# Attention's second head: key projections one row forward, low parts ahead of minima, weight split at the group's end

## The chip, the cores and the metric

The kernel runs on one core of a Trainium2 chip. A core has TensorE (PE, matrix products into PSUM), VectorE (DVE), ScalarE (ACT), GpSimd (POOL) and SyncE (SP, which here only issues DMAs). Each engine works through its own list of instructions in order and waits on semaphores for the others. The metric is the time of one execution in microseconds on the device; lower is better.

## The reference, cut to what matters

The input is x of 1024 tokens by 256 features. The reference adds, one after another, half of a mixture-of-experts layer, an attention layer and half of the same mixture layer again, each on a layer-normalized x. The change is inside attention:

```python
qs, ksem = heads(x @ wq_sem), heads(x @ wk_sem)              # 16 heads of 64
qg, kg = rope(heads(x @ wq_geo)), rope(heads(x @ wk_geo))    # 16 heads of 64
v = heads(x @ wv)                                            # 16 heads of 128
scores = g * (qs @ ksem.T) / sqrt(64) + (1 - g) * (qg @ kg.T) / sqrt(64)   # g = sigmoid(gate_logit), by head
attn = softmax(where(causal, scores, -1e9))
out = (attn @ v) @ wo
```

Here x is one sequence of 1024 tokens, and scores are causal.

## The kernel before, in words

All products are made in three passes: every operand is split into a high part (rounded to fp32r by ScalarE, or by a copy) and a low part (the rest, by VectorE or GpSimd), and the products high x high, high x low and low x high are added in PSUM (`three`).

Attention works on 8 groups of two heads. In a group, each head (`hh` = 0, 1) has 8 rows (`i` = 0 to 7) of 128 queries; row i has (i + 1) x 128 keys. A row passes through these steps: TensorE makes its scores into the PSUM tensor S (L1666 to L1668, `at_S`); VectorE adds the mask and takes the minimum over the keys (`lows`, L1557; the scores are held negated); ScalarE makes the exp with its sum (`exps`, L1429, `at_probs`); VectorE makes the reciprocal of the sum (`inverse`, L1563); TensorE transposes the exps in one or two batches of up to four 128 x 128 blocks (L1699, `at_TR`, two buffers in turn); ScalarE rounds them (`round_transposed`, L1438, `at_pt`); VectorE takes their low parts (`rest_transposed`, L1568), which also frees the buffer for the next batch but one.

Beside the rows there are tasks, written in the table `BESIDE`: for every step (hh, i) a list before the row's transposes (part 0) and one behind them (part 2). "X" and "S" are the projections of the next group's queries and keys ("X" the rotary half, "S" the semantic one; ("S", 0, h) is the queries', ("S", 1, h) the keys', h the half of the tokens); here S10 and S11 stand for ("S", 1, 0) and ("S", 1, 1). "G" is ScalarE's rounding of the rotated parts, "V" the values, "PV" the product of attention and values, "W" the output product, whose result VectorE adds to x (L1578). W10, W11, W20, W21 are its halves. X, S, V, PV and W write to one of two PSUM banks M in turn, and each waits until its last task but one has been read there (`bank_free`); for S that reading is ScalarE's high part (L1463, L1465) and then VectorE's low part (L1592, L1594), for PV L1485 and L1605.

All five engines run the same loop over (hh, i) and over four parts of each step; part 1 is the row's own transposes, rounding and low part. Where else an engine does its share is set by four tables: at step (hh, i), `SCORES_AT` gives the part in which TensorE makes the scores of row i + 2, `LOWS_AT` that of its minimum on VectorE, `EXPS_AT` of its exp on ScalarE, and `INVERSE_AT` of its reciprocal on VectorE. Within a part, these come ahead of the tasks. In steps 6 and 7 of the second head the row i + 2 is row 0 or 1 of the next group.

The weights of a later group are loaded by SP as they come free: w_qk into `raw_qk`, w_v and w_o in turn into `raw_vo`. ScalarE makes their high parts (`split`, L1491), behind the step `O_SPLIT` for w_o and behind `W_SPLIT` for w_qk and w_v; GpSimd makes the low parts (L1382), and SP loads the next weight when they are done.

Of the kernel before, what the change touches and what calls it, by code (L numbers as in the profile page):

```python
# [408 lines left out]
def ffn_phase(nc, name, kept, x, xh, xl, w_routed, consts, w_ffn, w_router, bias, xn_dram, y_dram, x_in, x_out, consts_in=None, start=None, begun=None):  # L409
# [706 lines left out]
BESIDE = {  # L1116
    (0, 0): ([], []),
    (0, 1): ([("X", 0, 0), ("PV", -1)], [("X", 0, 1)]),
    (0, 2): ([("V", 0), ("W", -1, 0)], []),
    (0, 3): ([("V", 1), ("W", -1, 1)], []),  # L1120
    (0, 4): ([("V", 2), ("G", 0)], [("V", 3)]),
    (0, 5): ([("S", 0, 0)], [("PV", 0)]),
    (0, 6): ([("X", 1, 0)], []),
    (0, 7): ([("X", 1, 1), ("W", 0, 0)], [("W", 0, 1), ("S", 0, 1)]),
    (1, 0): ([], []),
    (1, 1): ([("PV", 1)], []),
    (1, 2): ([], [("W", 1, 0)]),
    (1, 3): ([("S", 1, 0)], []),
    (1, 4): ([("S", 1, 1)], [("G", 1)]),
    (1, 5): ([("W", 1, 1)], [("PV", 2)]),  # L1130
    (1, 6): ([], []),
    (1, 7): ([("W", 2, 0)], [("W", 2, 1)]),
# [1 line left out]

STEPS = [(hh, i) for hh in range(2) for i in range(NT)]
SCORES_AT = dict(zip(STEPS, [1, 0, 0, 0, 0, 0, 0, 0,  0, 0, 2, 0, 1, 0, 1, 0]))
LOWS_AT = dict(zip(STEPS, [0, 0, 0, 0, 0, 0, 0, 0,  1, 0, 0, 0, 0, 0, 1, 0]))
EXPS_AT = dict(zip(STEPS, [3, 1, 1, 3, 2, 2, 2, 2,  1, 3, 3, 2, 3, 2, 0, 3]))
INVERSE_AT = dict(zip(STEPS, [3, 1, 3, 3, 2, 2, 3, 2,  1, 2, 3, 2, 3, 2, 1, 2]))

O_SPLIT, W_SPLIT = (0, 3), (1, 4)

PRO_CHUNKS = [("X", 0, 0), ("X", 0, 1), ("S", 0, 0), ("S", 1, 0), ("V", 0), ("V", 1),
              ("X", 1, 0), ("X", 1, 1), ("S", 0, 1), ("S", 1, 1)]
# [6 lines left out]
def chunks(first, last):  # L1151

    order = [t for step in sorted(BESIDE) for part in BESIDE[step] for t in part]
    return [t for t in order if t[0] in "XSVW" and not absent(t, first, last)]


def absent(task, first, last):

    return (first and (task[0] in ("PV", "W") and task[1] == -1 or task in PRO_READS[-2:])) or \
        (last and task[0] in ("X", "S", "G"))  # L1160
# [5 lines left out]
def group_base(g, first):  # L1166

    return len(PRO_CHUNKS) if first else FULL * g + len(PRO_CHUNKS) + len(chunks(True, False)) - FULL


def chunk_index(g, task, first, last):

    return group_base(g, first) + chunks(first, last).index(task)
# [12 lines left out]
def bank_of(task, first, last):  # L1186

    return ((len(PRO_CHUNKS) if first else RING_BASE) + ring(first, last).index(task)) % 2
# [37 lines left out]
def split_index(g, task, first, last):  # L1226

    mine, ahead = ([t for t in some if t[0] in "VS"] for some in (chunks(first, last), chunks(True, False)))
    return len(PRO_READS) + (0 if first else len(ahead) + 8 * (g - 1)) + mine.index(task)


def attention_phase(nc, name, ffn_sems, start, x, consts, w_qk, w_v, w_o, after, xn_dram, xn_stored):

    with ExitStack() as ctx:
        a = Names(nc, ctx, name)
        S = a.ps("S", [P, 4, HALF])
# [85 lines left out]
        def ahead(hh, i, group, last):  # L1322

            if i + 2 < NT:
                return group, hh, i + 2
            if hh == 0:
                return group, 1, i + 2 - NT
            return None if last else (group + 1, 0, i + 2 - NT)
# [90 lines left out]
        def _(act):  # L1419
            def exps(tile):  # L1420
                g, hh, i = tile
                T = tile_of(g, hh, i)
                act.wait_ge(low_ready, T + 1)
                if not isinstance(T, int) or T >= 3:

                    j = (i - 3) % NT
                    act.wait_ge(tr_ready, batch_of(g, hh, j) + len(batches(j)) - (BATCHES if i < 3 else 0))
                n = (i + 1) * P
                act.activation(probs_of(i, n), scores_of(i, n), ACT.Exp, bias=low[:, i % 4:i % 4 + 1], scale=-1.0,  # L1429
                               accum_out=total[:, i % 4:i % 4 + 1]).then_inc(exp_done, 1)  # L1430

            def round_transposed(g, hh, i):
                for c, (kt0, n) in enumerate(batches(i)):
                    b = batch_of(g, hh, i) + c
                    act.wait_ge(tr_ready, b + 1)
                    if c == 0 and i % QT == 0 and (not isinstance(g, int) or 4 * g + 2 * hh + i // QT >= 2):
                        act.wait_ge(pv_done, 4 * g + 2 * hh + i // QT - 1)
                    act.activation(pt_cells(HI, i // QT, kt0, n, i % QT), TR[:, (BATCH[i] + c) % 2, 0:n, :], ACT.Copy)\  # L1438
                       .then_inc(pt_hi, 1)
# [47 lines left out]
            def split(sem, n, done, hi, raw, after=None):  # L1487
                act.wait_ge(sem, 16 * n)
                if after is not None:
                    act.wait_ge(m_ready, after)  # L1490
                act.activation(hi, raw, ACT.Copy).then_inc(done, 1)  # L1491
# [11 lines left out]
            def group(g, par, first, last):  # L1503
                def beside(tasks):
                    for t in tasks:
                        if absent(t, first, last):
                            continue
                        nxt = t[0] in "XSG"
                        if t[0] in ("X", "S", "V"):
                            m = chunk_index(g, t, first, last)  # L1510
                        elif t[0] == "PV" and not (first and t[1] == 0):

                            m = chunk_index(g, ("W", t[1] - 1, 1), first, last) + 1 if t[1] >= 0 else \
                                group_base(g, first)
                        else:
                            m = None
                        bank = None if t[0] == "G" else bank_of(t, first, last)
                        task(t, g + 1 if nxt else g, 1 - par if nxt else par, first, last, m, bank)

                for hh in range(2):  # L1520
                    for i in range(NT):
                        tile = ahead(hh, i, g, last)
                        for part in range(4):
                            if tile is not None and EXPS_AT[hh, i] == part:
                                exps(tile)
                            if part == 1:
                                round_transposed(g, hh, i)
                            elif part < 3:
                                beside(BESIDE[hh, i][part // 2])
                        if (hh, i) == O_SPLIT:  # L1530
                            after = None if first else chunk_index(g, ("W", -1, 1), first, last) + 1
                            split(o_loaded, g + 1, wo_hi, wo[:, HI, :], raw_vo[:], after)
                        if (hh, i) == W_SPLIT and not last:
                            split(qk_loaded, g + 3, wqk_hi, wqk[:, HI, :], raw_qk[:],
                                  chunk_index(g, ("S", 1, 1), first, last) + 1)
                            split(v_loaded, g + 2, wv_hi, wv[:, HI, :], raw_vo[:])

            group(0, 0, True, False)
# [13 lines left out]
        def _(dve):  # L1552
# [7 lines left out]
            def inverse(tile, par):  # L1560
                g, hh, i = tile
                dve.wait_ge(exp_done, tile_of(g, hh, i) + 1)
                dve.reciprocal(inv_of(par, hh, i, 1), total[:, i % 4:i % 4 + 1]).then_inc(inv_ready, 1)  # L1563
# [59 lines left out]
            def group(g, par, first, last):  # L1623
                def beside(tasks):
                    for t in tasks:
                        if absent(t, first, last) or t[0] in "XG":
                            continue
                        nxt = t[0] == "S"
                        m = chunk_index(g, t, first, last) if t[0] == "W" else None
                        n_hi = split_index(g, t, first, last) if t[0] in ("V", "S") else None  # L1630
                        task(t, g + 1 if nxt else g, 1 - par if nxt else par, m, n_hi, bank_of(t, first, last))

                for hh in range(2):
                    for i in range(NT):
                        tile = ahead(hh, i, g, last)
                        for part in range(4):
                            if tile is not None and LOWS_AT[hh, i] == part:
                                lows(tile)
                            if tile is not None and INVERSE_AT[hh, i] == part:
                                inverse(tile, 1 - par if hh == 1 and i + 2 >= NT else par)  # L1640
                            if part == 1:
                                rest_transposed(g, hh, i)
                            elif part < 3:
                                beside(BESIDE[hh, i][part // 2])

            group(0, 0, True, False)
# [267 lines left out]
```

## Time and profile before

| | us |
|---|---|
| median of 3 runs | 726.17 (725.83 to 726.86) |
| the profiled execution | 728.31 |
| its span | 726.6 |
| TensorE's matmuls busy | 657.1 (90%) |
| weight loads busy | 562.0 (77%) |
| VectorE busy | 480.9 (66%) |
| ScalarE busy | 395.0 (54%) |
| GpSimd busy | 290.7 (40%) |

Attention fills the span from about 140 to 616 us; the mixture layers lie ahead of it and behind. The numbers are of one profiled execution. A matmul row's duration overlaps that of its neighbours, so the distance from one start to the next is what an instruction takes of TensorE's time. On the other engines a row starts up to 0.1 us before the one ahead of it has ended. In square brackets at the end of a row of the timeline stand the idle time ahead of it and what ended it. PEclk is the granted clock of TensorE as a share of the full one.

### The profile page before, as it was taken

The numbers are of one execution on the slowest core, as the hardware profiler recorded it, in microseconds if no ns is written. First come the engines' busy times: TensorE is split into PE (matmuls) and PEld (weight loads), VectorE is DVE, ScalarE is ACT, GpSimd is POOL, SyncE is SP. The second block draws the span as 40 slices with busy tenths as digits, with TensorE's granted clock in tenths as the row PEclk, the third lists the DMA queues.
The fourth block names the chain that finished last, engine by engine and source line by source line (L and its number), as shares of the span: only waits on it lengthen the run. The fifth ranks groups of instructions, "written<-read, shape, count | busy, mean of one in ns | idle before, by whom it ended". The sixth has DMA issues, their size and how long they took to land. (4 is left out here: it accounts for less than half of the span.)

```text
span 726.6 us, 11775 instructions
## 1 busy us (share of the span) xinstructions
PE 657.1 (90%) x3868; PEld 562.0 (77%) x3868; DVE 480.9 (66%) x1289; ACT 395.0 (54%) x884; POOL 290.7 (40%) x259
## 2 busy tenths in 40 slices
PE   8899977599899999999989999999998997989990
PEld 5678855488798889879879888987987987677870
DVE  6734469666857757767785775776778777854444
ACT  4345424575756747656575674765657554344430
POOL 1265356464354324326435433432643000066325
PEclk9789999799999999999999999999999999999995
DMA  8946541521403213032030321303113000956634
GB/s 296 345 126 148 117 149 48 123 65 32 103 1 73 50 53 72 1 102 56 19 102 2 73 53 49 74 1 102 43 32 73 1 1 28 318 189 175 128 95 144
DMA packets 36747, 66.50 MB, mean 92 GB/s; under 512 B 5904, under 2 KB 17040, under 8 KB 36560
## 3 DMA queue, kind: packets, MB, share of 16 engines
q1 hardware_dynamic: 32176, 53.42, 25.1%
q0 software_dynamic: 4512, 12.33, 7.7%
q8 instruction: 33, 0.54, 0.3%
q14 instruction: 26, 0.21, 0.1%
HBM read 37.68 MB, written 11.27 MB: 67 GB/s over the span
## 5 line engine op out<-in xcount | busy, mean ns | idle before, releaser
L1429 ACT ACTIVATE at_probs<-at_S,at_low 128x128 f32<-128x128 f32 (+7 forms) x128 | 95.3, 745 | 45.6 <-DVE at_low L1557 45.4
L1568 DVE TENSOR_TENSOR at_pt<-at_TR,at_pt 128x512 fp32r<-128x512 f32 (+1 forms) x192 | 100.5, 551 | 23.0 <-ACT at_pt L1438 20.7
L1557 DVE CUSTOM_DVE_ANT_0 at_S<-at_S,st_mask 128x128 f32<-128x128 f32 (+7 forms) x128 | 96.3, 752 | 6.1 <-PE at_S L1668 5.9
L1438 ACT ACTIVATE at_pt<-at_TR 128x512 fp32r<-128x512 f32 (+1 forms) x192 | 87.0, 490 | 22.8 <-PE at_TR L1699 22.2
L1699 PE MATMUL at_TR<-all_consts,at_probs 128*128 128x128 f32 x576 | 84.5, 274 | 13.5 <-DVE at_pt L1568 12.3
L603 POOL DMA_INDIRECT f_rows<-xn_dram,f_sources x62 | 59.6, 962 | 74.0 <-DVE f_sources L818 44.1
L1699 PEld LDWEIGHTS at_TR<-all_consts,at_probs 128*128 128x128 f32 x576 | 66.6, 140 | 23.1 <-issue 17.0
L212 POOL TENSOR_TENSOR st_rot<-st_rot,st_cs 128x512 f32<-128x512 f32 x15 | 19.4, 1290 | 156.1 <-ACT st_x L1452 151.7
L1666 PE MATMUL at_S<-all_qk 128*128 128x512 f32 (+1 forms) x192 | 72.9, 379 | 8.6 <-DVE at_v L1615 8.4
L1390 POOL TENSOR_TENSOR st_rot<-st_rot 128x512 f32<-128x512 f32 x28 | 35.6, 1292 | 80.2 <-ACT st_rot L1471 80.2
L1667 PE MATMUL at_S<-all_qk 128*128 128x512 f32 (+1 forms) x192 | 67.3, 350 | 0.0
L1668 PE MATMUL at_S<-all_qk 128*128 128x512 f32 (+1 forms) x192 | 67.3, 350 | 0.0
L1032 PE MATMUL f_bank<-un_w_routed,f_xt 128*128 x248 | 65.9, 389 | 1.1 <-ACT f_xt L673 1.1
L1666 PE MATMUL at_M<-at_pt,at_v 128*128 128x512 f32 (+2 forms) x184 | 64.8, 352 | 0.8 <-DVE at_v L1600 0.8
L1668 PE MATMUL at_M<-at_pt,at_v 128*128 128x512 f32 (+2 forms) x184 | 63.6, 346 | 0.0
L1667 PE MATMUL at_M<-at_pt,at_v 128*128 128x512 f32 (+2 forms) x184 | 63.5, 345 | 0.0
L836 DVE TENSOR_TENSOR f_b_hid<-f_bank,f_b_silu 128x128 f32<-128x128 f32 x62 | 18.1, 292 | 60.6 <-ACT f_b_silu L679 54.2
L1578 DVE SCALAR_TENSOR_TENSOR all_x<-at_M,at_inv,all_x 128x256 f32<-128x256 f32 x128 | 55.4, 474 | 3.0 <-PE at_M L1668 2.8
L1605 DVE TENSOR_TENSOR at_ot<-at_M,at_ot 128x512 fp32r<-128x512 f32 x31 | 21.4, 691 | 42.6 <-ACT at_ot L1485 42.6
L620 POOL DMA_INDIRECT f_rows<-y_dram,f_slots x32 | 31.0, 969 | 44.6 <-DMA y_dram<-f_rows 35.5
L1666 PEld LDWEIGHTS at_S<-all_qk 128*128 128x128 f32 x192 | 37.4, 195 | 13.6 <-DVE at_v L1615 8.8
L1032 PEld LDWEIGHTS f_bank<-un_w_routed,f_xt 128*128 128x128 f32 x248 | 43.5, 195 | 5.3 <-issue 1.7
(223 smaller groups left out, 1733.0 us busy)
## 6 DMA issues: line engine op xcount, KB each, us to landing
all_qk<-st_rot SPq DMA_DIRECT2D x120, 128.0 KB, 2.4
un_w_routed<-in_w_ffn SPq DMA_DIRECT2D x16, 768.0 KB, 11.5
y_dram<-f_rows SPq DMA_DIRECT2D x30, 256.0 KB, 2.5
st_raw_qk<-in_w_qk SPq DMA_DIRECT2D x9, 512.0 KB, 3.6
st_raw_vo<-in_w_v SPq DMA_DIRECT2D x8, 256.0 KB, 2.9
st_raw_vo<-in_w_o SPq DMA_DIRECT2D x8, 256.0 KB, 2.9
f_w_raw<-in_w_ffn SPq DMA_DIRECT2D x4, 384.0 KB, 4.1
xn_dram<-f_rows SPq DMA_DIRECT2D x3, 512.0 KB, 8.0
```

What stands on the lines that cost most here:

```text
L603: pool.indirect_dma_start(out=rows[:, j % SLOTS, :], out_offset=None, in_=xn_dram[:], in_offset=bass.IndirectOffsetOnAxis(ap=sources[:, j: ...
L1032: last = pe.matmul(bank[:, 2 + j % 2, 0:2 * F], xt[:, j % 2, k * P:(k + 1) * P], w_routed[:, bass.ds(w_of[j] + 2 * k * F, 2 * F)], start=( ...
L1390: pool.tensor_tensor(rot[:, 2 * which, :], rot[:, 2 * which, :], rot[:, 2 * which + 1, :], ALU.subtract).then_inc(geo_lo, 1)
L1429: act.activation(probs_of(i, n), scores_of(i, n), ACT.Exp, bias=low[:, i % 4:i % 4 + 1], scale=-1.0, accum_out=total[:, i % 4:i % 4 + 1]). ...
L1438: act.activation(pt_cells(HI, i // QT, kt0, n, i % QT), TR[:, (BATCH[i] + c) % 2, 0:n, :], ACT.Copy)\
L1557: dve.tensor_tensor_reduce(scores_of(i, n), scores_of(i, n), mask[:, N - n:N], 1.0, 3.0e38, ALU.add, ALU.min, low[:, i % 4:i % 4 + 1]).the ...
L1568: dve.tensor_tensor(pt_cells(LO, i // QT, kt0, n, i % QT), TR[:, (BATCH[i] + c) % 2, 0:n, :], pt_cells(HI, i // QT, kt0, n, i % QT).bitcas ...
L1578: op = dve.scalar_tensor_tensor(at, M[:, bank, j * D:(j + 1) * D], inv_of(par, hh, i + j, 1), at, ALU.mult, ALU.add)
L1666: pe.matmul(out, left[0], right[0], start=start, stop=False)
L1667: pe.matmul(out, left[0], right[1], start=False, stop=False)
L1668: return pe.matmul(out, left[1], right[0], start=False, stop=stop)
L1699: last = pe.transpose(TR[:, (BATCH[i] + c) % 2, k, :], row[:, (kt0 + k) * P:(kt0 + k + 1) * P], ident[:])
```

## The change

Nothing is computed otherwise, and no instruction is added or left out; the order changes on TensorE, VectorE and ScalarE, in the second head of each group. S10 moves from step 3 to step 2 and S11 from step 4 to step 3, both ahead of the row's transposes, and G1 from step 4 to step 3. In steps 4 and 5 VectorE makes the minimum of rows 6 and 7 behind the low parts of rows 4 and 5, not ahead of them. In step 5 it also makes W11's add behind them (`ROWS_FIRST`). In step 6, ScalarE's exp of the next group's row 0 moves behind its rounding of row 6. ScalarE's high part of w_v moves from the end of step 4 to the end of step 7.

```diff
-    (1, 2): ([], [("W", 1, 0)]),
-    (1, 3): ([("S", 1, 0)], []),
-    (1, 4): ([("S", 1, 1)], [("G", 1)]),
+    (1, 2): ([("S", 1, 0)], [("W", 1, 0)]),
+    (1, 3): ([("S", 1, 1)], [("G", 1)]),
+    (1, 4): ([], []),
     (1, 5): ([("W", 1, 1)], [("PV", 2)]),
...
-LOWS_AT = dict(zip(STEPS, [0, 0, 0, 0, 0, 0, 0, 0,  1, 0, 0, 0, 0, 0, 1, 0]))
-EXPS_AT = dict(zip(STEPS, [3, 1, 1, 3, 2, 2, 2, 2,  1, 3, 3, 2, 3, 2, 0, 3]))
+LOWS_AT = dict(zip(STEPS, [0, 0, 0, 0, 0, 0, 0, 0,  1, 0, 0, 0, 2, 2, 1, 0]))
+EXPS_AT = dict(zip(STEPS, [3, 1, 1, 3, 2, 2, 2, 2,  1, 3, 3, 2, 3, 2, 2, 3]))
 INVERSE_AT = dict(zip(STEPS, [3, 1, 3, 3, 2, 2, 3, 2,  1, 2, 3, 2, 3, 2, 1, 2]))
 
-O_SPLIT, W_SPLIT = (0, 3), (1, 4)
+ROWS_FIRST = ((1, 5),)
+
+O_SPLIT, W_SPLIT, V_SPLIT = (0, 3), (1, 4), (1, 7)
...
                         if (hh, i) == W_SPLIT and not last:
                             split(qk_loaded, g + 3, wqk_hi, wqk[:, HI, :], raw_qk[:],
                                   chunk_index(g, ("S", 1, 1), first, last) + 1)
+                        if (hh, i) == V_SPLIT and not last:
                             split(v_loaded, g + 2, wv_hi, wv[:, HI, :], raw_vo[:])
...
                             if part == 1:
                                 rest_transposed(g, hh, i)
-                            elif part < 3:
+                            elif part == 2 and (hh, i) in ROWS_FIRST:
+                                beside(BESIDE[hh, i][0] + BESIDE[hh, i][1])
+                            elif part == 2 or part == 0 and (hh, i) not in ROWS_FIRST:
                                 beside(BESIDE[hh, i][part // 2])
```

## Rows read from the trace of the kernel before

**Rows 1.** One stretch of attention: busy us (instructions) by engine, clock, DMA share, GB/s
```profile
330.00:380.00 50.00, 47.74 (x301) 42.38 (x299) 39.28 (x94) 33.95 (x74) 22.83 (x18) 1.00 0.25 64
```
**Rows 2.** Timeline of TensorE, rows behind idle time: start, us, what, [idle, releaser]
```profile
369.65 0.84 PE L1699 MATMUL at_TR<-all_consts,at_probs 128*128 128x128 f32 x6 [0.75 <-DVE at_pt L1568]
374.26 0.39 PE L1666 MATMUL at_M<-at_wo,at_ot 128*128 128x256 f32 x1 [0.34 <-DVE at_ot L1605]
376.32 1.06 PE L1699 MATMUL at_TR<-all_consts,at_probs 128*128 128x128 f32 x8 [1.08 <-DVE at_pt L1568]
...
551.37 0.85 PE L1699 MATMUL at_TR<-all_consts,at_probs 128*128 128x128 f32 x6 [0.77 <-DVE at_pt L1568]
```
**Rows 3.** Timeline of TensorE, second head, rows 1 to 5
```profile
358.04 0.71 PE L1699 MATMUL at_TR<-all_consts,at_probs 128*128 128x128 f32 x5
358.50 0.48 PE L1666 MATMUL at_S<-all_qk 128*128 128x512 f32 x1
...
360.42 0.39 PE L1666 MATMUL at_S<-all_qk 128*128 128x512 f32 x1
...
361.47 0.39 PE L1666 MATMUL at_M<-all_xh,st_wqk 128*128 128x512 f32 x1
...
362.88 0.60 PE L1699 MATMUL at_TR<-all_consts,at_probs 128*128 128x128 f32 x4
...
368.03 0.28 PE L1666 MATMUL at_M<-at_wo,at_ot 128*128 128x256 f32 x1
```
**Rows 4.** Timeline of ScalarE, second head, rows 3 to 5
```profile
363.07 1.20 ACT L1463 ACTIVATE all_qk<-at_M 64x512 fp32r<-64x512 f32 x2 [1.39 <-PE at_M L1668]
...
364.79 0.90 ACT L1429 ACTIVATE at_probs<-at_S,at_low 128x768 f32<-128x768 f32 x1
...
367.53 1.15 ACT L1471 ACTIVATE st_rot<-st_rot 128x512 fp32r<-128x512 f32 x2
368.57 1.01 ACT L1429 ACTIVATE at_probs<-at_S,at_low 128x896 f32<-128x896 f32 x1
...
369.56 1.06 ACT L1491 ACTIVATE st_wqk<-st_raw_qk 128x1024 fp32r<-128x1024 f32 x1
...
371.02 0.88 ACT L1438 ACTIVATE at_pt<-at_TR 128x512 fp32r<-128x512 f32 x2
371.76 1.15 ACT L1429 ACTIVATE at_probs<-at_S,at_low 128x1024 f32<-128x1024 f32 x1
```
**Rows 5.** Timeline of VectorE, second head, rows 2 to 6
```profile
359.89 0.81 DVE L1557 CUSTOM_DVE_ANT_0 at_S<-at_S,st_mask 128x640 f32<-128x640 f32 x1
...
364.30 1.39 DVE L1592 TENSOR_TENSOR all_qk<-at_M,all_qk 64x512 fp32r<-64x512 f32 x2 [1.35 <-ACT all_qk L1463]
...
366.40 1.08 DVE L1557 CUSTOM_DVE_ANT_0 at_S<-at_S,st_mask 128x896 f32<-128x896 f32 x1
...
368.82 0.89 DVE L1568 TENSOR_TENSOR at_pt<-at_TR,at_pt 128x512 fp32r<-128x512 f32 x2
...
369.78 1.21 DVE L1557 CUSTOM_DVE_ANT_0 at_S<-at_S,st_mask 128x1024 f32<-128x1024 f32 x1
...
370.91 0.87 DVE L1578 SCALAR_TENSOR_TENSOR all_x<-at_M,at_inv,all_x 128x256 f32<-128x256 f32 x2
371.70 1.01 DVE L1568 TENSOR_TENSOR at_pt<-at_TR,at_pt 128x512 fp32r<-128x512 f32 x2
...
373.52 0.69 DVE L1605 TENSOR_TENSOR at_ot<-at_M,at_ot 128x512 fp32r<-128x512 f32 x1 [0.33 <-ACT at_ot L1485]
...
375.00 0.16 DVE L1563 RECIPROCAL at_inv<-at_total 128x1 f32<-128x1 f32 x1 [0.53 <-ACT at_probs L1429]
```
**Rows 6.** Stretches around two stops outside attention, columns as in rows 1
```profile
102.00:104.96 2.96, 0.40 (x4) 0.22 (x3) 2.72 (x11) 1.69 (x3) 2.35 (x3) 1.00 0.36 102
...
638.00:640.00 2.00, 0.82 (x4) 0.82 (x5) 1.97 (x4) 0.43 (x2) 1.39 (x1) 0.85 1.02 398
640.00:642.00 2.00, 2.00 (x12) 2.00 (x11) 1.86 (x7) 1.67 (x2) 1.40 (x2) 0.50 0.57 191
```

## The prediction

> **What bounds the kernel now.** The change touches only the attention phase, so I read that first, by stretches of 50 us: in the one from 330 to 380 us TensorE's matmuls are busy 47.74 of 50 us at a granted clock of 1.00, VectorE 39.28 and ScalarE 33.95 [rows 1]. TensorE is the bound, and it works strictly in the written order: a wait that stops it lengthens the kernel, and a wait that goes shortens it. So the second view is its timeline, read for idle time. One of the eight groups of two heads (the fourth, 320 to 380 us) has three stops that count, all in rows 5 to 7 of the second head [rows 2]: the transposes of row 5 wait for row 4's low parts (0.75 us of idle, 0.9 by starts: the product before them begins at 368.03, takes 0.71, and the transposes begin at 369.65), the output product W20 waits for VectorE's low part of `ot` (0.34, by starts 0.5), and row 7's transposes wait for row 6's low parts (1.08, by starts 1.25). With some tenths elsewhere that is 2.75 us a group. The same stop stands in seven groups, the last at 551.37, so the period is (551.37 - 369.65) / 3 = 60.6 us [rows 2]. Seven groups could win 7 x 2.75 = 19 us at the very best.
>
> Third, the timelines of ScalarE and VectorE across these rows [rows 4, 5]. ScalarE runs from 363.07 (high part of S10) almost without a gap to the exp of row 7 at 371.76. VectorE idles 1.35 us before the low part of S10 and then works without a gap through the minimum of row 6, S11's low part, row 4's low parts (368.82) and row 7's minimum. The two engines work ahead of each other: row 6's minimum stands at 366.40, its exp at 368.57, and so VectorE's reciprocal behind it (which waits for that exp) meets a finished exp. That lead is what the change spends.
>
> **The change, step by step.** I keep the clock of the fourth group of before, and take each engine's new order with the durations of the old rows. Starts of neighbours overlap by some 0.1 us, so I use start-to-start times; a semaphore costs about 0.05 us to ScalarE or VectorE, and 0.1 to TensorE.
>
> *S10 ahead of row 2's transposes.* After row 1's two transposes (358.04 + 0.13) S10 starts at 358.17 and takes 1.41 (361.47 to 362.88) plus 0.09 behind transposes [rows 3]. Row 2's transposes end at 359.9, and the scores of row 4 reach VectorE at 361.2 instead of 359.8. VectorE's list has the minimum of row 4 at the head of row 2, ahead of S10's low part, so it stands still from 359.97 to 361.25. The idle 1.35 us before S10's low part [rows 5] goes, and this 1.3 comes for it: no gain. Then minimum 0.87 (to 362.1), S10 low 1.40 (to 363.5), row 2's low parts 0.47, W10's add 0.80, row 5's minimum 0.95: 365.8.
>
> *S11 follows in the M buffer.* There are two banks, and S11 now comes two products behind S10, so it waits until VectorE has read S10: TensorE is ready at 362.8 (W10, row 5's scores), and starts at 363.6. First new stop, 0.8 us. S11 is done at 365.2: ScalarE gets it at 365.2, against 365.7 before, though it was moved a whole row.
>
> *ScalarE.* S11's high part 1.2, row 3's rounding 0.5, exp of row 5 1.0, the two G1 copies 1.1 (now ahead of row 4's rounding), row 4's first rounding 0.55 [rows 4]: 365.2 + 4.3 = 369.5. VectorE's row 4 low parts start at 369.55, not 368.82 as before, and end at 370.4, in spite of being put ahead of the minimum.
>
> *TensorE meanwhile.* Row 4's fifth transpose uses the TR buffer of row 3, whose low part VectorE writes only behind S11's low part: 366.45 + 1.4 + 0.65 = 368.5. TensorE is there at 367.0 (365.0 + 0.35 transposes + 1.3 scores of row 6 + 0.35). Second new stop, 1.6 us. Scores of row 7 (1.5) and W11 (0.7) end at 371.0, and row 5's transposes start without a stop: 1.3 us behind the 369.65 of before.
>
> *Minima behind the low parts.* Each step's reciprocal is that of the same row as its minimum, and waits for the exp between them. Moved behind, the three stand in one chain with nothing in front: row 6's minimum 370.4 + 1.1 = 371.5; exp 1.1 to 372.65; the wqk copy 1.0 to 373.6; row 5's first rounding to 374.15; VectorE's row 5 low parts 1.0 to 375.15; row 7's minimum 1.27 to 376.4; exp 1.24 to 377.65; then reciprocal 0.1, W11's add 0.85 (moved behind it), PV2's low part 0.7: 379.2 [rows 4, 5]. TensorE stops before row 6's transposes (free at 373.95, low part of row 5 there at 374.9: 1.05 us, third stop) and before W20 from 376.1 to 379.3: fourth stop, 3.15 us. W20 is 5.0 us behind its 374.26.
>
> *The next group's first exp, moved behind row 6's rounding, its reciprocal left ahead of row 6's low parts.* VectorE: minimum to 379.5, waits 0.5 for the exp (as the 0.53 of idle at 375.00 [rows 5]), reciprocal, first low part to 380.75. Row 7's transposes start at 380.9 against 376.32: 4.6 us late, a fifth stop of 0.75.
>
> Sum for a group: stops of 0.8 + 1.6 + 1.05 + 3.15 + 0.75 = 7.35 us where 2.75 stood: +4.6. Behind row 7 all three engines are late by the same 4.6, so the next group starts in the old alignment and pays again.
>
> *Split of wv at the group's end.* It takes about 0.5 us out of ScalarE between the wqk copy and row 5's rounding [rows 4]; my chain has used that. At the end of row 7 it lies beside a long run of TensorE (row 0 and 1 products, PV3) and I cost it at nothing; without cover it is 0.6 a group. GpSimd's low part, and SP's load of w_o behind it, come some 10 us later, needed only in rows 2 and 3 of the next group. GpSimd's split of wqk slips by 3 us with its ScalarE copy (369.56 to 372.65), SP's load of the next wqk behind it; the first is needed in row 1 of the next group, the second a group later; G1's copies come about as early as before (367.9 against 367.53), so the eight moves on SP behind them don't change. What this part can win is in the chain already, so its own bounds are 0 and 7 x 0.6 = +4 us; I take 0, since ScalarE has more idle time than that beside the long run.
>
> *The last group* has no S, no G and no next tile: only row 7's minimum and exp (2.5 us) come between PV2's copy and row 5. It had a slack of about 1 us; I take +1.4, bounds 0 and +3.
>
> Total: 7 x 4.6 + 1.4 = +33.6 us. The profiled execution took 728.31 us, span 726.6, 2.1 above the median of 726.17. 728.3 + 33.6 = 761.9 for a profiled one; for the median **759.8 us**.
>
> Uncertainty of each stop is a few tenths a group (whether row 4's fifth transpose stops for 1.6 or 1.3; how much of the W11 add is hidden), together plus or minus 1 us a group, 7 us in all: the likeliest case's own range is 753 to 767.
>
> **Rivals.** (1) *The clock falls as well.* The fourth and fifth stops leave TensorE with under 2 us of work between 373.95 and 380.9. In this trace a stop of 2.57 us was passed at clock 1.00, while around 639 us, with a stop of 1.58 and thin work before it, it fell: 0.85, then 0.50 over 2 us [rows 6]. The price is 0.15 x 2 + 0.5 x 2 and a tail, some 1.6 us of clock a time, if it falls in work that counts: up to 7 x 1.6 = 11 us, 771 us. Against: the matmuls between the stops are full ones, and part of the half-speed time would lie in the stop. The Trainium skill ("TensorE: Matmul & The Clock Gate", Part 1: The HAM clock gate) says that an idle TensorE is put back to half rate and has to earn the full one again; by it the 3.15 us stop would be the place. 15%.
>
> (2) *Only the first half is paid.* If VectorE or ScalarE catches up in rows 5 and 6 (shorter waits for exp than I chain), the group keeps the 1.3 us of row 5's transposes: 7 x 1.3 = 9, 735 us. For it: VectorE has a fifth and ScalarE a third of its time free [rows 1]. Against: they are bound here by their order, not by work. 12%.
>
> (3) *Faster.* The low parts come ahead of everything, as said; row 5's and row 7's transposes find them done, and ScalarE, relieved of S10 early and of wv, has them rounded in time. The three stops of [rows 2] go: 7 x 2.65 = 18.6, 707.6 us. It decides at row 4's low parts: they would have to end before 369.4, and row 6's before 376.1. For it: ScalarE's dense stretch from 363 to 373 us is the cause of the stops now. Against: S11 reaches ScalarE hardly earlier, and each minimum is followed by the wait for its own exp. 7%.
>
> (4) *No change*, new stops as long as the old: 4%.
>
> **How the numbers follow.** Forecast 62%, rivals 15, 12, 7 and 4%. A measurement can tell some 0.2% (1.5 us) from no change. Slower: 62 + 15 + 12 = 89%, same 4%, faster 7%. The range leaves out the rivals (2) to (4) for the most part, so it is 745 to 772.
>
> **What would show it.** Right: the period of the groups grows from 60.6 to about 65.2 us, alike in seven groups; TensorE's timeline has in each an idle time of some 3 us before W20 (waiting for `at_ot`), 1 us before row 6's transposes, 1.6 inside row 4's and 0.8 before S11; VectorE's reciprocals of rows 6 and 7 stand behind 1 us of idle each that ScalarE's exp ends, and ScalarE's exps of rows 6 and 7 behind 1.9 us that the minima end. Wrong: an S11 that starts with no stop, row 4's low parts before 369 us on this clock, or a W20 less than 3 us late; and a granted clock under 1.00 within the groups means rival (1).

## The result, and the profile after

The changed kernel takes 768.79 us (median of 5 runs, 767.58 to 773.08), against 726.23 us of the kernel before on the same chip: a ratio of 1.0592, 95% interval 1.0559 to 1.0625. It is slower, 9 us above the predicted 759.8: inside the stated range of 745 to 772, but above the 753 to 767 that the likeliest case, at full clock, was given. The profiled execution took 770.03 us, its span is 768.3.

The stretch from 145 to 600 us, first of the kernel before and then of the changed one (us of the stretch; busy us of TensorE's matmuls, weight loads, VectorE, ScalarE, GpSimd; granted clock; DMA share; GB/s):

```profile
145.00:600.00 455.00, 437.86 (x2711) 387.84 (x2710) 321.99 (x789) 286.71 (x626) 177.81 (x134) 1.00 0.20 49
```
```profile
145.00:600.00 455.00, 412.64 (x2450) 364.53 (x2450) 296.21 (x712) 267.20 (x573) 175.71 (x132) 0.96 0.20 48
```

In the same 455 us TensorE issues 2450 matmuls, not 2711, and it isn't only idle more: the clock is 0.96 where it was 1.00. So two things have to be found, stops and half rate. The stops are in TensorE's timeline. These are one group's rows behind idle time, the fourth group again, the one of [rows 2]; each carries at its end the idle time before it and who ended it (the view ends within row 7's transposes and counts five of the eight; the last row is the first stop again, in the seventh group):

```profile
381.74 0.51 PE L1671 MATMUL at_M<-all_xh,st_wqk 128*128 128x512 f32 x1 [0.46 <-DVE all_qk L1595]
386.86 0.33 PE L1704 MATMUL at_TR<-all_consts,at_probs 128*128 128x128 f32 x1 [1.34 <-DVE at_pt L1571]
393.10 0.95 PE L1704 MATMUL at_TR<-all_consts,at_probs 128*128 128x128 f32 x7 [0.88 <-DVE at_pt L1571]
397.37 0.39 PE L1671 MATMUL at_M<-at_wo,at_ot 128*128 128x256 f32 x1 [2.96 <-DVE at_ot L1608]
399.00 1.30 PE L1704 MATMUL at_TR<-all_consts,at_probs 128*128 128x128 f32 x5 [0.63 <-DVE at_pt L1571]
...
580.11 0.50 PE L1671 MATMUL at_M<-all_xh,st_wqk 128*128 128x512 f32 x1 [0.46 <-DVE all_qk L1595]
```

They are the five stops of the forecast, in its order: S11 behind its bank, row 4's fifth transpose, row 6's transposes, W20, row 7's transposes. The sum of idle is 6.3 us a group, against 2.2 in [rows 2]. What makes the longest of them stands in the timelines of VectorE and of ScalarE, here of the third group (311 to 332 us):

```profile
320.77 0.89 DVE L1571 TENSOR_TENSOR at_pt<-at_TR,at_pt 128x512 fp32r<-128x512 f32 x2 [0.85 <-ACT at_pt L1440]
321.57 1.09 DVE L1560 CUSTOM_DVE_ANT_0 at_S<-at_S,st_mask 128x896 f32<-128x896 f32 x1
...
323.88 0.16 DVE L1566 RECIPROCAL at_inv<-at_total 128x1 f32<-128x1 f32 x1 [1.17 <-ACT at_probs L1431]
325.32 1.02 DVE L1571 TENSOR_TENSOR at_pt<-at_TR,at_pt 128x512 fp32r<-128x512 f32 x2 [1.27 <-ACT at_pt L1440]
326.26 1.22 DVE L1560 CUSTOM_DVE_ANT_0 at_S<-at_S,st_mask 128x1024 f32<-128x1024 f32 x1
...
328.81 0.16 DVE L1566 RECIPROCAL at_inv<-at_total 128x1 f32<-128x1 f32 x1 [1.27 <-ACT at_probs L1431]
328.89 0.88 DVE L1581 SCALAR_TENSOR_TENSOR all_x<-at_M,at_inv,all_x 128x256 f32<-128x256 f32 x2
329.68 0.68 DVE L1608 TENSOR_TENSOR at_ot<-at_M,at_ot 128x512 fp32r<-128x512 f32 x1
```
```profile
316.51 1.20 ACT L1465 ACTIVATE all_qk<-at_M 64x512 fp32r<-64x512 f32 x2 [2.08 <-PE at_M L1673]
...
322.75 1.01 ACT L1431 ACTIVATE at_probs<-at_S,at_low 128x896 f32<-128x896 f32 x1 [1.85 <-DVE at_low L1560]
...
323.75 1.05 ACT L1493 ACTIVATE st_wqk<-st_raw_qk 128x1024 fp32r<-128x1024 f32 x1
324.70 0.86 ACT L1440 ACTIVATE at_pt<-at_TR 128x512 fp32r<-128x512 f32 x2
327.57 1.11 ACT L1431 ACTIVATE at_probs<-at_S,at_low 128x1024 f32<-128x1024 f32 x1 [2.01 <-DVE at_low L1560]
328.68 0.59 ACT L1487 ACTIVATE at_ot<-at_M 128x512 fp32r<-128x512 f32 x1
```

The two engines hand one piece of work to and fro. VectorE idles while ScalarE makes an exp, and ScalarE idles while VectorE makes a minimum: 1.17 and 1.27 us on the one, 1.85 and 2.01 on the other. In [rows 4] and [rows 5] the same instructions stand one behind the other without such gaps. The two engines had 27 us of idle time together in the 50 us of [rows 1]; that they wait for each other in these few sets the time all the same.

The other part, half rate, is seen in the stretches behind the long stop of the same group (columns as above):

```profile
326.00:328.00 2.00, 1.31 (x10) 1.13 (x10) 1.54 (x4) 0.43 (x1) 1.24 (x1) 1.00 0.69 152
328.00:330.00 2.00, 0.00 (x0) 0.00 (x0) 1.19 (x4) 2.00 (x5) 0.00 (x0) 0.98 0.00 0
330.00:332.00 2.00, 1.58 (x6) 1.35 (x6) 1.48 (x6) 0.59 (x3) 0.00 (x0) 0.50 0.00 0
332.00:334.00 2.00, 2.00 (x10) 1.98 (x10) 1.69 (x6) 0.60 (x1) 0.00 (x0) 0.50 0.03 8
334.00:336.00 2.00, 2.00 (x9) 1.94 (x9) 1.84 (x5) 1.57 (x4) 0.32 (x1) 0.50 0.00 0
336.00:338.00 2.00, 2.00 (x9) 1.65 (x8) 1.44 (x6) 0.95 (x3) 0.95 (x1) 0.81 0.11 6
```

For 6.8 us in all the clock stands at 0.50 (1.2 GHz of 2.4). In the 11 us that begin 13 us behind S11's start, the mean clock of the seven groups is 0.69, 0.84, 0.69, 0.84, 0.84, 0.69 and 0.84: it falls in every one of them, for about 7 us or for about 3.5. It falls around the end of the stop before W20: in four groups 0.3 to 1.1 us before W20 begins, in three 0.4 to 0.8 us after. A look at busy time alone hides it: at half rate row 7's eight transposes count as 1.94 us busy, where they are 1.06 in [rows 2].

### The profile page after: what moved, and what is told of

The parts are those of the page before. It is cut to its first block and busy times, and to the rows that moved or that the text cites. A ratio compares the mean times of both kernels' runs of the same rounds, so it can differ in the third digit from the quotient of the medians.

```text
span 768.3 us, 11775 instructions
## 1 busy us (share of the span) xinstructions
PE 673.3 (88%) x3868; PEld 575.2 (75%) x3868; DVE 484.6 (63%) x1289; ACT 397.8 (52%) x884; POOL 291.2 (38%) x259
## 5 line engine op out<-in xcount | busy, mean ns | idle before, releaser
L1704 PE MATMUL at_TR<-all_consts,at_probs 128*128 128x128 f32 x576 | 92.1, 289 | 17.1 <-DVE at_pt L1571 16.8
L1704 PEld LDWEIGHTS at_TR<-all_consts,at_probs 128*128 128x128 f32 x576 | 72.3, 149 | 27.2 <-DVE at_pt L1571 11.1
L1671 PE MATMUL at_S<-all_qk 128*128 128x512 f32 (+1 forms) x192 | 74.3, 387 | 8.6 <-DVE at_v L1618 8.4
L1672 PE MATMUL at_S<-all_qk 128*128 128x512 f32 (+1 forms) x192 | 67.9, 354 | 0.0
L1673 PE MATMUL at_S<-all_qk 128*128 128x512 f32 (+1 forms) x192 | 67.8, 353 | 0.0
L1032 PE MATMUL f_bank<-un_w_routed,f_xt 128*128 x248 | 64.2, 381 | 1.8 <-ACT f_xt L673 1.8
L1671 PE MATMUL at_M<-at_wo,at_ot 128*128 128x256 f32 x128 | 41.7, 326 | 23.6 <-DVE at_ot L1608 22.2
L1671 PE MATMUL at_M<-all_xh,st_wqk 128*128 128x512 f32 x112 | 47.4, 424 | 3.7 <-DVE all_qk L1595 3.2
```

The costliest lines, as they stand in the source:

```text
L1032: last = pe.matmul(bank[:, 2 + j % 2, 0:2 * F], xt[:, j % 2, k * P:(k + 1) * P], w_routed[:, bass.ds(w_of[j] + 2 * k * F, 2 * F)], start=( ...
L1671: pe.matmul(out, left[0], right[0], start=start, stop=False)
L1672: pe.matmul(out, left[0], right[1], start=False, stop=False)
L1673: return pe.matmul(out, left[1], right[0], start=False, stop=stop)
L1704: last = pe.transpose(TR[:, (BATCH[i] + c) % 2, k, :], row[:, (kt0 + k) * P:(kt0 + k + 1) * P], ident[:])
```

## The experiments

The theory after the result: the loss is (a) waits that follow from the order in which each engine takes its work, some 7 x 4.6 us as forecast, and (b) half rate around the longest of them, the rest. Rivals: the forward move of S costs most; the last 9 us are DMA or the late w_v; the exp behind the rounding costs too. All ratios are to the kernel before, run on the same chip with the kernel in question.

**S10, S11 and G1 forward alone** (label s_forward)

```diff
-    (1, 2): ([], [("W", 1, 0)]),
-    (1, 3): ([("S", 1, 0)], []),
-    (1, 4): ([("S", 1, 1)], [("G", 1)]),
+    (1, 2): ([("S", 1, 0)], [("W", 1, 0)]),
+    (1, 3): ([("S", 1, 1)], [("G", 1)]),
+    (1, 4): ([], []),
```

> Only S10, S11 and G1 one step earlier on all engines; minima, exps and the split of wv stay as before. My theory (each engine's order makes the stops): S11 waits about 0.5 us for its bank, row 4's fifth transpose 1.3 us, row 5's transposes no longer wait; row 6's minimum still stands ahead of row 4's low parts, so PV2's low part and row 7's transposes come about 1.4 us late: 7 x 1.4 = +10, about 736 us, and no TensorE stop above 1.6 us, so the granted clock in attention stays 1.00. Rival (the forward move is what costs most): over 745 us, with the stop of 3 us before W20 here too. Second rival (earlier keys help by themselves): under 726 us.

Measured: 734.51 us against 729.06, ratio 1.0079 (1.0050 to 1.0108), +5.5 us where +10 was expected. The clock is 1.00 from 145 to 600 us. TensorE's stops in one group:

```profile
304.43 0.50 PE L1666 MATMUL at_M<-all_xh,st_wqk 128*128 128x512 f32 x1 [0.47 <-DVE all_qk L1592]
309.53 0.33 PE L1699 MATMUL at_TR<-all_consts,at_probs 128*128 128x128 f32 x1 [1.33 <-DVE at_pt L1568]
316.33 0.39 PE L1666 MATMUL at_M<-at_wo,at_ot 128*128 128x256 f32 x1 [0.28 <-DVE at_ot L1605]
318.39 1.07 PE L1699 MATMUL at_TR<-all_consts,at_probs 128*128 128x128 f32 x8 [1.08 <-DVE at_pt L1568]
```

The first two stops belong to this edit, with the lengths they have in the changed kernel. The stop of 0.75 us before row 5's transposes in [rows 2] is gone, as the forecast had it. From S11's start in the first group (181.29 us) to that in the seventh (550.66) a group takes 61.56 us, where the kernel before takes 60.53. So the move of S costs 1.0 us a group, not the 1.4 expected, and is not the main cost.

**Minima and add behind the low parts alone** (label minima_behind)

```diff
-LOWS_AT = dict(zip(STEPS, [0, 0, 0, 0, 0, 0, 0, 0,  1, 0, 0, 0, 0, 0, 1, 0]))
+LOWS_AT = dict(zip(STEPS, [0, 0, 0, 0, 0, 0, 0, 0,  1, 0, 0, 0, 2, 2, 1, 0]))
...
+ROWS_FIRST = ((1, 5),)
...
-                            elif part < 3:
+                            elif part == 2 and (hh, i) in ROWS_FIRST:
+                                beside(BESIDE[hh, i][0] + BESIDE[hh, i][1])
+                            elif part == 2 or part == 0 and (hh, i) not in ROWS_FIRST:
```

> Only VectorE's order: minima of rows 6 and 7 and W11's add behind the low parts of rows 4 and 5. My theory: row 5's transposes lose half of their wait (0.5 us won), but the chain minimum, exp, copy of wqk and wv, rounding, low part, minimum, exp, PV2 low part makes W20 4.2 us late and row 7's transposes as well: 7 x 4.2 + 1.4 = 31 us, 757 us at full clock; TensorE then stops for over 3 us in each group and the clock falls to half behind it, as in the changed kernel, for another 8 us: 765 us. Rival (the forward move of S is as much to blame): under 745 us. If the clock isn't behind the last 9 us of the changed kernel: 757 us with stops as long as these.

Measured: 768.38 us against 729.06, ratio 1.0555 (1.0514 to 1.0595): +39 us by itself. The clock from 145 to 600 us is 0.94, and around the stop before W20, in the third group, it is

```profile
325.00:336.00 11.00, 8.52 (x41) 7.50 (x42) 7.98 (x24) 5.54 (x15) 0.00 (x0) 0.74 0.21 73
```

This one edit to VectorE's order makes nearly the whole loss. It does also what it was written to do: the stop before row 5's transposes shrinks from 0.75 to 0.23 us. The half microsecond that it wins there is paid back several times over: row 6's transposes and W20 stop for 1.93 and 2.78 us.

Here the clock doesn't wait for the stop before W20, as it was expected to. In all seven groups it is down before W20 begins, and in three of them while row 6's transposes run, with only their own stop behind them. So in the first group (two rows of TensorE, then two stretches):

```profile
190.63 1.70 PE L1703 MATMUL at_TR<-all_consts,at_probs 128*128 128x128 f32 x7 [1.93 <-DVE at_pt L1570]
194.88 0.58 PE L1670 MATMUL at_M<-at_wo,at_ot 128*128 128x256 f32 x1 [1.92 <-DVE at_ot L1607]
```
```profile
190.50:191.00 0.50, 0.37 (x2) 0.41 (x3) 0.50 (x2) 0.00 (x0) 0.50 (x1) 0.66 1.05 201
191.00:191.50 0.50, 0.50 (x5) 0.50 (x4) 0.50 (x1) 0.00 (x0) 0.50 (x2) 0.50 0.87 209
```

**The late split of w_v alone** (label wv_late)

```diff
-O_SPLIT, W_SPLIT = (0, 3), (1, 4)
+O_SPLIT, W_SPLIT, V_SPLIT = (0, 3), (1, 4), (1, 7)
...
+                        if (hh, i) == V_SPLIT and not last:
                             split(v_loaded, g + 2, wv_hi, wv[:, HI, :], raw_vo[:])
```

> Only ScalarE's high part of w_v from the end of step 4 to the end of step 7 (GpSimd's low part and SP's load of w_o follow it). My theory: row 7's exp and PV2's copy come 0.5 us earlier, W20 stops no longer, row 7's transposes come 0.45 us earlier: 7 x 0.45 = -3 us, 723 us. Rival (it collides with the next group's start: values or w_o late): 730 us or more, with waits of TensorE on the values in rows 2 and 3 of the next group. No change: 726.

Measured: 726.03 us against 729.06 on that chip, ratio 0.9963 (0.9943 to 0.9982). A small gain, as expected: the stop before W20 is gone, and no new one came up on TensorE with the values or w_o. The rival falls, and late weights are no part of the loss.

**Work in place of the long stop** (label after_filled): the changed kernel with

```diff
+FILL = 12
...
+                        if (hh, i) == (1, NT - 1) and not last:
+                            for _ in range(FILL):
+                                pe.matmul(S[:, 1, :], xh[:, 0, 0:P], xh[:, 0, 0:HALF], start=True, stop=True)
```

> The changed kernel with 12 more matmuls of 512 columns on TensorE at the head of step 7 of the second head in seven groups, into a bank that is overwritten after them (their results are not used): some 2.8 us of work in place of the 3 us stop. Theory (half clock makes the changed kernel 9 us slower than its order alone): the clock stays 1.00 through attention, and the time falls by 8 to 9 us, to 760, though work is added. Rival (the 9 us are longer waits, DMA or something else): 769 us or more.

Measured: 761.38 us, ratio 1.0443 (1.0413 to 1.0472) where the changed kernel has 1.0592. With 84 matmuls more, the kernel is 1.5% faster, about 11 us. The clock and the stop before W20:

```profile
145.00:600.00 455.00, 428.74 (x2596) 376.13 (x2595) 300.83 (x729) 270.31 (x585) 177.04 (x133) 1.00 0.20 49
```
```profile
327.21 0.39 PE L1672 MATMUL at_M<-at_wo,at_ot 128*128 128x256 f32 x1 [0.19 <-DVE at_ot L1609]
```

Only TensorE's activity was touched. The added matmuls fit into the stop, as W20 still waits 0.19 us for VectorE behind them, and the stops ahead of them have their old lengths. That separates the two terms. In this profile S11's start moves from 181.83 to 570.96 us over six groups, 64.86 us a group: against the (551.37 - 188.17) / 6 = 60.53 of before, the order costs 4.3 us a group. The changed kernel's period is (580.11 - 182.20) / 6 = 66.32: the clock costs 1.46 more on average, 1.9 to 2.1 us in the groups with the longer half rate and 0.6 to 1.2 in the others. The last group can be read as well: from row 7's transposes of the seventh group to the mixture layer's first products (L912) it is 61.64 us here (588.21 to 649.85) and 60.16 in the kernel before (558.03 to 618.19), +1.5. Together that is 7 x (4.33 + 1.46) + 1.5 = 42.0 us, and the difference of the spans is 41.7 (768.3 - 726.6).

**The changed kernel with the minima and the add put back** (label after_minima_back)

```diff
-LOWS_AT = dict(zip(STEPS, [0, 0, 0, 0, 0, 0, 0, 0,  1, 0, 0, 0, 2, 2, 1, 0]))
+LOWS_AT = dict(zip(STEPS, [0, 0, 0, 0, 0, 0, 0, 0,  1, 0, 0, 0, 0, 0, 1, 0]))
-ROWS_FIRST = ((1, 5),)
+ROWS_FIRST = ()
```

> The changed kernel with VectorE's minima of rows 6 and 7 and W11's add put back ahead of the low parts; S10, S11, G1 forward, the first exp behind row 6's rounding and wv's late split stay. My theory (the chain through the minima makes the 3 us stop and by it the half clock): the stop before W20 and every half clock in attention go; left are the forward move's stops (0.5 and 1.3 us, less the one of row 5), partly paid back by the other two edits: ratio to the kernel before 1.003, between 0.998 and 1.008. Rival (the exp behind the rounding, with its reciprocal left ahead of row 6's low parts, costs by itself): 1.012 or more.

Measured: 730.93 us against 728.0, ratio 1.0038 (1.0020 to 1.0056), with the clock at 1.00. Of 42 us, all but some 3 go with this one edit, now taken from the other side. A group takes 60.82 us ((547.82 - 182.89) / 6), 0.3 more than in the kernel before.

**Only row 6's minimum behind** (label row6_only; the changed kernel with)

```diff
-LOWS_AT = dict(zip(STEPS, [0, 0, 0, 0, 0, 0, 0, 0,  1, 0, 0, 0, 2, 2, 1, 0]))
+LOWS_AT = dict(zip(STEPS, [0, 0, 0, 0, 0, 0, 0, 0,  1, 0, 0, 0, 2, 0, 1, 0]))
-ROWS_FIRST = ((1, 5),)
+ROWS_FIRST = ()
```

> The changed kernel with row 7's minimum and W11's add put back ahead of row 5's low parts; only row 6's minimum stays behind row 4's. By my chain row 6's minimum and exp (2.2 us) stay exposed, row 7's don't: W20 stops for under 1 us, row 6's transposes for some 1.6 us, row 7's come 2.5 us late: 7 x 2.5 + 1 = +18.5 us at full clock, ratio 1.025, no stop of 3 us and no half clock. Rival (both minima are needed for the loss, one alone is hidden): 1.010 or less. Rival (row 6's does it all): over 1.04.

Measured: 743.73 us, ratio 1.0215 (1.0180 to 1.0250), +16 us for the expected 18.5, with the clock at 1.00. No stop inside the seven groups is over 1.43 us, and there is none before W20. A group takes 62.43 us ((554.43 - 179.87) / 6). So row 6's minimum costs 1.6 us a group (62.43 - 60.82); its own length and that of its exp are 2.1. Row 7's, together with W11's add, costs 2.4 (64.86 - 62.43, at full clock), and its own length and that of its exp are 2.3. Only with both does half rate come on top. The add was moved with row 7's minimum in every kernel here, so its own share is not shown.

**Row 7's reciprocal last** (label inverse7_last; the changed kernel, with the add in the wait for the exp)

```diff
-INVERSE_AT = dict(zip(STEPS, [3, 1, 3, 3, 2, 2, 3, 2,  1, 2, 3, 2, 3, 2, 1, 2]))
+INVERSE_AT = dict(zip(STEPS, [3, 1, 3, 3, 2, 2, 3, 2,  1, 2, 3, 2, 3, 3, 1, 2]))
```

> The changed kernel with one edit: VectorE makes W11's add and PV2's low part ahead of the reciprocal of row 7, so that the add lies in the wait for row 7's exp. By my chain PV2's low part then ends 0.8 us earlier: the stop before W20 shrinks from 2.95 to about 2.2 us, the order part falls by 7 x 0.8 = 5.5 us, and if the stop of 3 us is what drops the clock, half rate goes in most groups as well: 754 to 763 us, ratio 1.036 to 1.050. Rival (the reciprocal's wait is covered anyway by ScalarE's exp and PV2's high part): ratio 1.057 or more.

Measured: 768.63 us, ratio 1.0570 (1.0551 to 1.0589), not to be told from the changed kernel's 1.0592: the rival's, and my expectation missed. VectorE's timeline shows why:

```profile
326.66 0.87 DVE L1581 SCALAR_TENSOR_TENSOR all_x<-at_M,at_inv,all_x 128x256 f32<-128x256 f32 x2
328.56 0.69 DVE L1608 TENSOR_TENSOR at_ot<-at_M,at_ot 128x512 fp32r<-128x512 f32 x1 [1.03 <-ACT at_ot L1487]
```

The add does leave the chain, but ScalarE's high part of PV2 (0.6 us), which had lain beside it, is what is late next; the stop before W20 shrinks by 0.37 us (to 2.58), not by 0.8. And the clock falls behind that one too:

```profile
329.00:331.00 2.00, 1.57 (x7) 1.30 (x7) 1.47 (x7) 0.85 (x4) 0.00 (x0) 0.61 0.00 0
331.00:333.00 2.00, 2.00 (x10) 2.00 (x11) 1.69 (x6) 0.63 (x2) 0.00 (x0) 0.54 0.04 8
```

**The first exp behind the rounding, alone and with its reciprocal** (labels exp_behind, exp_inv_behind)

```diff
-EXPS_AT = dict(zip(STEPS, [3, 1, 1, 3, 2, 2, 2, 2,  1, 3, 3, 2, 3, 2, 0, 3]))
+EXPS_AT = dict(zip(STEPS, [3, 1, 1, 3, 2, 2, 2, 2,  1, 3, 3, 2, 3, 2, 2, 3]))
```

and in the second kernel also

```diff
-INVERSE_AT = dict(zip(STEPS, [3, 1, 3, 3, 2, 2, 3, 2,  1, 2, 3, 2, 3, 2, 1, 2]))
+INVERSE_AT = dict(zip(STEPS, [3, 1, 3, 3, 2, 2, 3, 2,  1, 2, 3, 2, 3, 2, 3, 2]))
```

> Only ScalarE's exp of the next group's row 0 behind its rounding of row 6; the reciprocal stays ahead of row 6's low parts. My theory: the rounding no longer waits for the minimum, the low parts start when the exp is done, 0.4 us earlier than before: 7 x 0.4 = -3 us, ratio 0.996. Rival (VectorE now waits for a later exp): 1.002 or more.

Measured: 724.52 us against 728.0, ratio 0.9974 (0.9952 to 0.9997), hardly clear of the noise; the stop before row 7's transposes is 0.65 or 0.66 us in all seven groups, 1.08 in [rows 2].

> Exp and reciprocal of the next group's row 0 behind row 6's rounding and low parts. Nothing but the minimum stands ahead of row 6's low parts on VectorE, so row 7's transposes wait 0.1 us for it, not 1.1: 7 x 1.0 = -7.5 us, ratio 0.990. Rival (the stop only moves to the next group's first rows, as the exp of row 0 is late there): 0.996 or more.

Measured: 721.72 us, ratio 0.9924 (0.9898 to 0.9950). The edit of the change wins a little; what holds the rest back is the reciprocal that was left ahead of row 6's low parts and now waits for a later exp. Moved along, it ends the stop before row 7's transposes altogether.

**Both good edits together, on the kernel before** (label combo: exp_inv_behind and wv_late)

> Exp and reciprocal of the next group's row 0 behind row 6, and wv's split at the end of the group; S and the minima as before the change. Both gains add, as they act on stops one behind the other (before W20 and before row 7's transposes): 7 x 1.5 = -10.5 us, ratio 0.986. Rival (they overlap): 0.990. What is left is the 0.75 us stop before row 5's transposes.

Measured: 717.32 us against 728.0 on that chip, ratio 0.9867 (0.9837 to 0.9897): faster than both kernels. Of the three stops of [rows 2] one is left in each group, before row 5's transposes:

```profile
364.62 0.85 PE L1700 MATMUL at_TR<-all_consts,at_probs 128*128 128x128 f32 x6 [0.75 <-DVE at_pt L1569]
```

## Why the prediction was right, and where it fell short

- *The bound and the order's cost.* Right: TensorE's stops carry over into the time. The order costs 4.3 us a group (after_filled against before), forecast 4.6. The predicted 759.8 is a ratio of 1.046, and after_filled, the changed order at full clock, has 1.0443. (The forecast's stops are reckoned by starts, which reads some 0.15 us more than the idle time given below.)
- *S10 and S11 forward.* Right in both stops and in what they win: S11 waits 0.46 us of idle (0.8 forecast), row 4's fifth transpose 1.34 (1.6), row 5's transposes don't wait. S11's high part came on ScalarE behind 2.08 us of idle, 7.1 us behind row 1's transposes where it was 7.6 before: the move brought it hardly forward, as forecast.
- *Minima behind the low parts.* Right, and the main term: exps behind 1.85 and 2.01 us of idle (1.9 forecast for each), reciprocals behind 1.17 and 1.27 (1.1 and 1.24), row 6's transposes behind 0.88 (1.05), W20 behind 2.96 (3.15). minima_behind and after_minima_back show from both sides that this is where the loss comes from.
- *The first exp behind the rounding.* Right in the chain, 0.53 us of wait for the exp as forecast; the stop before row 7's transposes is 0.63 or less (0.75). That this part of the change wins by itself the forecast didn't say; exp_behind has 0.3%, with an interval that nearly touches no change.
- *The late split of w_v.* Costed at nothing beyond what the chain had; alone it wins 0.4%.
- *The last group.* +1.5 us, forecast +1.4.
- *The clock.* This is the step that failed. The forecast left the clock at 1.00 and gave half rate 15%, as a rival, at up to 1.6 us a group. It fell in all seven groups and cost 1.46 each on average, 10 us; order and clock together are the 771 us of that rival, and 768.8 was measured. That the result lies inside the range is owed to this rival, which the range left in. The mechanism was named and the chance mis-sized. I set against it that the matmuls between the stops are full ones, and the trace shows that they didn't keep the clock up. That part of the slow time would lie in the stop was right: with the clock at half for some 34 us over the seven groups (3 x 6.8 + 4 x 3.4), 17 us of work at full clock are lost, and 10 show in the time. The rest doesn't show because the clock was down in part while TensorE stood still, and because slower work took up the stop before row 7's transposes, which is 0.66 us in after_filled and gone in the third group. So the price of 1.6 us came out near partly by luck: it was worked out from some 3 us of half rate that all count, and there were 3.4 to 6.8 us, of which part doesn't.

The Trainium skill ("TensorE: Matmul & The Clock Gate", Part 1: The HAM clock gate) says that idleness halves the clock and work has to win it back. By that the half rate is a second price of the same stops, and the trace agrees: after_filled, which takes away nothing but the idleness before W20, has the clock at 1.00 and gets 11 us back.

In the summed waits one sees how the change could look good: the line that was largest before from 145 to 600 us, transposes waiting for low parts (12.1 us of TensorE's idle time in 13 waits), is what it goes for, and minima_behind does shorten its first stop. The summed waits don't say that the low parts are late because of a chain through both engines, and that the instruction put back starts the next link of that chain.

## What to carry to other kernels

Where two engines pass work to and fro, ask of each instruction what the other engine waits for, and try it first even if a product waits for the other one: here a minimum of 1.1 us moved behind a low part of 0.9 us cost 1.6 us in every group, and the next one, with the add, 2.4. A wait written at a fixed place (the reciprocal) has to move together with what it waits for; moved along, the same edit went from 0.3% to 0.8% of gain. And where a new stop of some microseconds on TensorE is forecast, its price can be more than its length: give the half rate on the work behind it a fair chance (here it came in every group), and try filling the stop with matmuls that no one needs, which won 1.5% here.

## What the runs showed of the hardware that I had not expected

The length of one stop didn't decide whether the clock fell. In minima_behind it fell up to 0.6 us behind the end of a stop of 1.93 us in three groups, with a stop of 0.23 us and 3 us of dense work just ahead of it, and stayed down for about 10 us, the stop before W20 among them (in the other four groups it fell later, but ahead of W20, for about 7). A stop of 2.58 us inside a group (inverse7_last, 0.88 us of idle and little work just ahead of it) was followed by 0.61 and 0.54. But the 2.57 us stop of [rows 6] at 102 us was passed at 1.00, with a stop of 1.04 us and some 1.5 us of work ahead of it.

Once it fell, the half rate lasted about 3.5 us in some groups of the changed kernel and about 7 in others (mean clock over the same 11 us 0.84 or 0.69), with the same waits ahead of it. The rows show one difference: in the three groups with the longer one the clock had fallen 0.5 to 1.1 us before W20 began, in the four others from 0.3 us before it to 0.8 us after. Why it falls earlier in one group than in another was not tried, nor where between row6_only (stops of 1.33, 1.42 and 0.73 us, clock 1.00) and minima_behind it begins to fall.
